# Expert tiles of a two-layer kernel: the second weight matrix read in place through a register address

**Profiler page.** The page is one execution under the profiler, slowest core; times in us unless marked ns, Lnnn a source line. Parts: engine busy times, 40 slices in busy tenths (PEclk is TensorE's granted clock), DMA queues, the critical chain, the costliest instruction groups (busy, mean ns, idle before and its releaser), DMA issues.

```text
span 1085.7 us, 21937 instructions
## 1 busy us (share of the span) xinstructions
PE 916.9 (84%) x8068; PEld 463.8 (43%) x8069; DVE 808.2 (74%) x1651; ACT 617.8 (57%) x947; POOL 414.4 (38%) x648
## 2 busy tenths in 40 slices
PE   1414899999999999978792979999999999997994
PEld 1200222222222222456791545555555555554983
DVE  6419799999999996242565259889998999986355
ACT  3400577777777778644122556656666666654843
POOL 2000000100000002305352048998788787786232
PEclk9755799999999999976796889999999999998997
DMA  2965012303203000410126201110000000000113
GB/s 62 178 135 109 11 22 46 62 11 62 54 15 67 1 2 2 128 29 32 54 61 196 75 28 31 36 38 27 26 27 26 24 27 23 27 21 16 38 49 96
DMA packets 66666, 53.55 MB, mean 49 GB/s; under 512 B 8436, under 2 KB 58068, under 8 KB 66565
## 3 DMA queue, kind: packets, MB, share of 16 engines
q1 hardware_dynamic: 63493, 46.73, 19.2%
q0 software_dynamic: 3072, 5.48, 1.6%
HBM read 38.21 MB, written 13.69 MB: 48 GB/s over the span
## 4 chain that ended last, share of the span: by engine, by line
PE 68%; DVE 11%; POOL 7%; issue 4%; ACT 4%; DMA 3%; SPq 2%; DVEq 0%; ACTq 0%; POOLq 0%
PE ps L986 11%; PE ps L972 10%; PE ps L939 8%; PE ps L1243 8%; PE ps L1206 7%; PE ps L1107 4%; PE ps L1117 4%; PE ps L1219 3%; PE ps L1194 3%; POOL m_tokens_sorted L532 2%; DVE mx_halves L1377 2%; PE ps L1227 2%; SPq L346 2%; PE ps L1177 1%; DVE stats L1293 1%
## 5 line engine op out<-in xcount | busy, mean ns | idle before, releaser
L1377 DVE TENSOR_REDUCE mx_halves<-ps 128x1 f32<-128x512 f32 x512 | 330.0, 686 | 43.3 <-PE ps L939 37.6
L744 ACT ACTIVATE arena<-ps 128x1024 f32<-128x1024 f32 x256 | 248.1, 1021 | 147.4 <-PE ps L972 147.2
L1554 DVE TENSOR_REDUCE key_max<-ps 128x64 f32<-128x1024 f32 x128 | 156.6, 1223 | 37.5 <-PE ps L1206 32.6
L939 PE MATMUL ps<-arena 48*128 48x512 bf16 x512 | 106.1, 411 | 60.8 <-DMA arena<-k_parts 36.7
L1206 PE MATMUL ps<-arena 64*128 64x256 f32 x1024 | 134.1, 382 | 5.6 <-ACT arena L848 4.6
L856 ACT ACTIVATE arena<-ps 128x1024 f32<-128x1024 f32 x128 | 131.0, 1024 | 12.3 <-PE ps L1227 10.5
L986 PE MATMUL ps<-arena 128*32 128x512 f32 x1024 | 137.2, 608 | 0.6 <-ACT arena L744 0.6
L972 PE MATMUL ps<-arena 123*128 123x512 bf16 x512 | 135.6, 386 | 2.0 <-DMA arena<-max_rows 1.7
L865 ACT ACTIVATE xnT_and_red<-ps 128x256 f32<-128x256 f32 x128 | 49.1, 383 | 131.0 <-DVE xnT_and_red L1583 127.1
L567 POOL CAST max_parts<-neg_max 128x16 bf16<-128x16 f32 x16 | 3.1, 192 | 301.9 <-DVE neg_max L1366 301.9
L939 PEld LDWEIGHTS ps<-arena 48*128 48x128 bf16 x512 | 24.8, 93 | 216.3 <-DVE mx_halves L1377 175.0
(11 more groups left out here) (251 smaller groups left out, 1292.8 us busy)
## 6 DMA issues: line engine op xcount, KB each, us to landing
arena<-v_padded SPq DMA_DIRECT2D x128, 64.0 KB
arena<-q_parts SPq DMA_DIRECT2D x120, 64.0 KB
arena<-in_L_ffn_w SPq DMA_DIRECT2D x2, 2048.0 KB, 8.8
arena<-in_L_ffn_w SPq DMA_DIRECT2D x16, 256.0 KB, 6.5
m_tokens_sorted<-arena SPq DMA_DIRECT2D x2, 1548.0 KB, 16.7
arena<-m_tokens_sorted SPq DMA_DIRECT2D x48, 64.5 KB, 1.8
arena<-k_parts SPq DMA_DIRECT2D x40, 64.0 KB
q_parts<-arena SPq DMA_DIRECT2D x12, 128.0 KB, 2.6
```

The source lines that it names most:

```text
L744: act.activation(probs[:, k % 2, 2 * pair:2 * pair + 2, :], ps[:, 2 * pair:2 * pair + 2, :], ACT.Exp, scale=SCALE) \
L939: pe.matmul(ps[:, MX + (r + half) % MXN, :], Qs[side, slot, (qh * HG + h) * CH + q * P:(qh * HG + h) * CH + (q + 1) * P], keys[side, slot, ...
L1377: dve.tensor_reduce(mxh[:, X % 2, i % 2, i // 2:i // 2 + 1], ps[:, MX + r % MXN, :], AX, ALU.max, negate=True).then_inc(sem("ring_taken"), 1)
L1554: dve.tensor_reduce(cmax[:, n % 2].rearrange("p (g s) -> p g s", s=TB), ps[:, t:t + 2, :].rearrange("p a (g s j) -> p (a g) s j", s=TB, j= ...
```

**Old kernel.**

- time, median of 3 (lowest to highest): 1080.26 us (1079.23 to 1086.17)
- the profiled execution: its time / its span: 1087.41 us / 1085.7 us
- PE busy / weight loads (PEld): 916.9 us (84%) / 463.8 us (43%)
- DVE / ACT / POOL busy: 808.2 us (74%) / 617.8 us (57%) / 414.4 us (38%)
- first and last start of the first-matrix products, both layers: 523.4 us, 1066.9 us
- PE's share of the chain that ended last: 68%, of it first-matrix products 4%, second-matrix products 4%

**Task.**

```python
def _moe_mlp(x, gate_w, gate_b, w1, w2):                      # first layer
    logits = xf @ gate_w + gate_b
    one_hot = jax.nn.one_hot(jnp.argmax(logits, axis=-1), E, dtype=xf.dtype)
    h = jax.nn.gelu(jnp.einsum('td,edh->teh', xf, w1), approximate=True)
    y = jnp.einsum('teh,ehd->ted', h, w2)
    out = jnp.einsum('te,ted->td', one_hot, y)
...
# second layer
    idx = jnp.argmax(gates, axis=1)
    h = jax.nn.gelu(jnp.einsum('td,edf->etf', x, w1) + b1[:, None, :], approximate=False)
    y = jnp.einsum('etf,efd->etd', h, w2) + b2[:, None, :]
    out = jnp.take_along_axis(y, idx[None, :, None], axis=0)[0]
```

**Patch.** The second matrix is no longer copied to the ring. `wall` is laid out anew, per expert: first matrix, first bias, second matrix (before: first matrix, second matrix, first bias), so that the copy takes a contiguous 512 words per partition in m0 (before 1024) and 516 in m1 (before 1028). PE reads the tile's expert into a register before the second product, in both layers (before: only in m1, ahead of the bias product), and takes the moving operand of the four products from `wall` at an address worked out from that register. PE also waits once for the weights' transfers before each run of tiles.

```diff
-EW = HID + FT * D
-EWB = EW + FT
+W2AT = HID + FT
+EWB = W2AT + FT * D
...
-    wcur, at = carve(at, [P, ER, EWB])
+    wcur, at = carve(at, [P, ER, W2AT])
...
-            width = EWB if self.tag == "m1" else EW
+            width = W2AT if self.tag == "m1" else HID
             e = self.eng.value_load(tile_expert[0:1, bass.ds(n, 1)], min_val=0, max_val=E - 1)
             self.copy(wcur[:, u % ER, 0:width], wall[:, bass.ds(e, 1), 0:width].rearrange("p o w -> p (o w)")) \
                 .then_inc(sem("tile_w_ready"), 1)
...
-                load(wall[:, e, HID:EW].rearrange("p (f d) -> p f d", d=D),
+                load(wall[:, e, W2AT:EWB].rearrange("p (f d) -> p f d", d=D),
                      w2_d[e].rearrange("(f p) d -> p f d", p=P), f"{tag}_weights")
             if b1_d is not None:
-                load(wall[:, :, EW:EWB], b1_d.rearrange("p (e f) -> p e f", f=FT), f"{tag}_weights")
+                load(wall[:, :, HID:W2AT], b1_d.rearrange("p (e f) -> p e f", f=FT), f"{tag}_weights")
...
-                                          bias=wcur[:, s, EW + f:EW + f + 1])
+                                          bias=wcur[:, s, HID + f:HID + f + 1])
...
+                e = pe.value_load(tile_expert[0:1, bass.ds(turn * XR + u, 1)], min_val=0, max_val=E - 1)
                 for f in range(FT):
-                    m = pe.matmul(ps[:, 4 + s, 0:D], hid[:, s, f, :], wcur[:, s, HID + f * D:HID + (f + 1) * D],
+                    w2 = wall[:, bass.ds(e, 1), W2AT + f * D:W2AT + (f + 1) * D].rearrange("p o w -> p (o w)")
+                    m = pe.matmul(ps[:, 4 + s, 0:D], hid[:, s, f, :], w2,
                                   start=f == 0, stop=f == FT - 1 and tag == "m0")
                 if tag == "m1":
-                    e = pe.value_load(tile_expert[0:1, bass.ds(turn * XR + u, 1)], min_val=0, max_val=E - 1)
                     m = pe.matmul(ps[:, 4 + s, 0:D], ones[0:1, :], b2_row[:, bass.ds(e * D, D)],
                                   start=False, stop=True)
...
             pe.wait_ge(sem(f"{tag}_experts_ready"), 1)
+            pe.wait_ge(sem(f"{tag}_weights"), 16 * (1 + E + (tag == "m1")))
             turned(n0 // XR, 0)
```

**Predicted.** The tensor engine was taken to set the pace in both runs of 24 expert tiles. Shorter copies -3 us and PE's register work +7 us gave net +4, 1084 us, range 1075 to 1104.

**After the run.** New time over old: 1.0045, so close to no change.

The changed kernel takes 1088.21 us (median of 20 runs, 1084.22 to 1092.80), the kernel before, on the same chip, 1082.95 us (20 runs, 1079.23 to 1088.56). The ratio is 1.0045, 95% interval 1.0028 to 1.0061: slower by about 4.9 us by the ratio, 5.3 us between the medians. The profiled execution has a span of 1086.6 us (before 1085.7 us); the two spans differ by less than the medians do, since runs of one kernel scatter by some 9 us, so what follows compares stages and not spans.

A forecast was written before the change was run, and what follows sets the result against it.

The forecast's parts named there:

- the shorter copies 3 us: Both layers: halved weight copies give back 3 us, only where a product waited for the copy.
- stalls: First-layer tiles: about four products waiting for a late copy, 0.35 us each, estimated; 1.4 us given back.
- forecast: 1.0 us: Second layer's fill: two copies of 1.06 us stand before the first gelu; halving them gives 1.0 us.
- 7 us on PE: Both layers: register loads and register addresses for four products per tile add 7 us on PE.
- 0.2 us over each first-layer tile: First layer: each tile gains a register load and register addresses, 0.2 us for each of 24 tiles, 4.8 us.
- 0.1 us over each second-layer tile: Second layer: the load only moves and four products take register addresses, 0.1 us a tile, 2.4 us.
- 0.34 us of each steady second-layer tile: Bias matmul: unexplained part of 2.46 us beyond 19 passes (2.12), the only price for register load and address.
- The rival: Both layers: each register product costs PE's sequencer 0.1 us unhidden, about 25 us less 3, 1102 us; slower by over 1%: 0.35.
- The other case: Both layers: PE's queue hides load and addresses wholly, only the -3 us stay, 1077 us; no separate chance given.

The follow-up runs named there:

- PE's part: Kernel before, copies whole, with only PE's register load behind the gelu wait and second products from `wall` at a register address: 1.0060 of before.

**Why the prediction was right in sum, and where its terms were misplaced.**

The main cause: reading the second matrix through a register put a load and address work behind the wait for the gelu, and at the start and end of a run of tiles PE has little or nothing else queued: in the second layer its first and last second-matrix products start 0.80 and 0.79 us after the gelu instead of 0.13 and 0.06 us. With only that load moved ahead of the wait, for all tiles, the kernel took 0.9978 of the time before (0.9959 to 0.9998) instead of 1.0045 (1.0028 to 1.0061); moved for just the first tile of each run, 0.9992 (0.9970 to 1.0013). So what the load's place costs outweighs what the shorter copies give back, 3.1 us by themselves.

1. The forecast was 1084 us, +4 us, no change that counts; measured was +4.9 us, ratio 1.0045. It named PE as what sets the pace in both runs of tiles. That held: 1.90 us in most steady tiles of the first layer and 2.46 us in the second's, before and after.

2. It gave the shorter copies 3 us. With the copies halved and the second products at a fixed address (expert 0's matrix for every tile) the kernel took 0.9971 of the time before, 3.1 us less, some 2.5 us of it in the first layer's run of tiles and 0.5 in the second's. The copies fell from 0.69 to 0.43 us on DVE and from 1.06 to 0.63 us on ACT, and it counted only where a product waited: the five stalls of 0.30 to 0.45 us behind late copies in the first layer's tiles fell to two of under 0.2 us, and in the second layer the first gelu started 0.8 us sooner after the first transpose (forecast: 1.0 us).

3. It put 7 us on PE. With PE's part alone, copies whole, the kernel took 1.0060 of before, 6.5 us more. The sum was right, the place was not, so that 7 and 6.5 us agree is luck. It was spread as 0.2 us over each first-layer tile and 0.1 us over each second-layer tile; the steady tiles of the second layer stayed at 2.46 us with four register addresses more. The first layer's tiles do lose something, near the turn of the loop, where three tiles took 2.17, 2.52 and 2.07 us instead of 1.90. Over its last fifteen tiles, up to the last transpose, the traces show 28.93 us with short copies and a fixed address, 30.24 us in the changed kernel and 30.30 us with all loads ahead of the wait; with whole copies 30.76 us before and 32.08 us with PE's part. That is 1.3 us, under 0.1 us a tile, which moving the load does not give back. Most of the loss is tied to the first tile of each run, whose load, moved alone, gave back 0.53%.

4. It read 0.34 us of each steady second-layer tile, beyond its matrix passes, as a bound for what a register load and an address may cost, while leaving room for the bias product's one-row shape. After the change the load no longer stands ahead of the bias product and the tile still takes 2.46 us. It takes 2.46 us as well with the load ahead of the wait, so nothing shows that the load has a part in it. What the 0.34 us are (the one-row shape, or the bias product's own register address) no run here separates.

5. The rival, 0.1 us for every product through a register and 1102 us, fell: each address costs 46 ns in PE's queue, hidden in the second layer's steady tiles and nearly so in the first's. The other case, all hidden and 1077 us, is nearly what was measured with the load ahead of the wait (0.9978 of before, about 2.4 us less). What was missed is that a queue hides nothing at the ends of a pipeline, where it is empty by construction; the code alone shows this, since the load stands after the wait.

6. The visible gaps that the load's place causes sum to about 2 us, counted by what moving the load took off them (0.65 us in the second layer's fill, that is at its first tiles, 0.3 in the first's, 0.45 and 0.64 in the two tails, that is at the last tiles), while moving it gave back 7 us. In the traces the rest lies in two things. One is a wait for the tokens of a tile in the first layer, 1.28 and 1.49 us in two traces of the changed kernel. All four traces with the first tile's load behind the wait took 10.56 to 11.49 us from the fourth transpose to the ninth, the four others, the kernel before among them, 9.75 to 10.05 us; in the code the seventh tile's tokens wait for the first tile's result to be stored. The other is a longer stretch at 1.2 GHz in the first 70 us of the second layer: 10.2 and 10.3 us in the changed kernel, 3.4 us in each of the three traces that had short copies and no gap in the fill. Four traces with the gap have 6.8, 10.2, 10.3 and 13.6 us. As an estimate from two tiles of the changed kernel, 4.54 us at the low clock and 2.46 us at the high one, 6.8 us more at the low clock cost about 3 us. That the gap is worth more than its length is shown, by the time with the first tile's load moved alone. That it works through the clock is not settled: the kernel before had 8.6 us at 1.2 GHz without any such gap, two of the four traces with the gap had the clock back less than 4 us after the first product, as two of those without it had, and some of the slow stretches come 35 us behind the fill.

**What to carry to other kernels.**

When work is added to an engine that sets the pace, ask what it hides behind at the first and last steps of its pipeline, not only in the steady loop. Register loads that do not depend on the engine waited for belong ahead of the wait for it: here the same load cost 0.67% behind it. And a change that sums to little may be two that cancel: the halves measured alone (0.9971 and 1.0060) showed it, and with one line moved the whole took 0.9978.

**What was not expected of the hardware.**

A register load from SBUF on PE took 303 ns, the work on it 151 ns, an address 46 ns, and from the end of the gelu to the first product it came to 0.80 us; with products queued none of it showed in 2.46 us tiles, and under 0.1 us a tile in the first layer. The clock in the second layer fell at different places in two traces of one kernel, with the same 10 us at 1.2 GHz. The Trainium skill, page "TensorE: Matmul & The Clock Gate", section "What's actually happening", says that the number of slow matmuls at the start of one kernel varies from run to run. No row here shows a kernel's first matmuls, but the fills of these two traces varied in that way: 10.2 us at 1.2 GHz in one, 3.4 us in the other. Why a token tile came late in the first layer (a tile load of 3.67 us in the first trace of the changed kernel, a result store of 4.45 us in the second, where the store ahead of that load took 2.23 us and the load behind that store 1.91 us) stays open.
